# Fetching one gathered column of every fourth chunk row by row from the sync engine, with row addresses in registers

## What was changed

Every fourth chunk from chunk 5 on (5, 9, ..., 97: 24 chunks in each of the two layers) gathers only 15 columns on GpSimd. The sync engine fetches the 128 rows of column 15 with 128 DMAs of one row each, into one of three tiles `fetched`. It loads eight row numbers at a time from SBUF into registers and uses them as addresses; the numbers are multiplied by 32 once, ahead of the loop. When all 128 rows have landed and the chunk's `hs` tile is free, one more DMA (`deliver`) copies them from `fetched` into `hs`. The consumers wait for the gathers and, in such chunks, for `delivered` as well. In the plain sum the fetches come between the clears of `hd_rows`; in the tensor layer a quarter of them (32) is issued in each of four chunks, among the loads of `radial_t`.

```diff
+FETCHED = range(5, 2 * PAIRS, 4)
+FETCHERS, AT_ONCE = 3, 8
...
+                last_of = A["src"].rearrange("(p t c) -> c t p", p=EP, c=CH)[CH - 1]
+                sp.dma_start(fetch_at[:, :], last_of[FETCHED.start::FETCHED.step, :], allow_slow_non_contiguous=True).then_inc(fetch_in, 16)
...
+            def fetch(sp, n, first, end):
+
+                j = n % FETCHERS
+                if first == 0 and n >= FETCHERS:
+                    sp.wait_ge(delivered, 16 * (n - FETCHERS + 1))
+                for p in range(first, end, AT_ONCE):
+                    sp.reg_load(fetch_regs, fetch_at[n:n + 1, p:p + AT_ONCE])
+                    for r in range(AT_ONCE):
+                        at = sp.snap(fetch_regs[r], min_val=0, max_val=(NPAD - 1) * FEAT)
+                        sp.dma_start(fetched[j][p + r:p + r + 1, :], flat_h[bass.ds(at, FEAT)].unsqueeze(0)).then_inc(fetched_in[j], 16)
+
+            def deliver(sp, n):
+
+                j, t = n % FETCHERS, FETCHED[n]
+                sp.wait_ge(fetched_in[j], (n // FETCHERS + 1) * (16 * EP))
+                sp.dma_start(rows[t % 2][:, CH - 1, :], fetched[j][:, :]).then_inc(delivered, 16)
+
+            def here(eng, t):
+
+                missing = [f for f in FETCHED if f <= t and f % 2 == t % 2]
+                eng.wait_ge(gathered[t % 2], 16 * (CH * (t // 2 + 1) - len(missing)))
+                if t in FETCHED:
+                    eng.wait_ge(delivered, 16 * (FETCHED.index(t) + 1))
 
             def gather(pool, t, k, keep_step):
-                for g in range(CH):
+                for g in range(CH - 1 if t in FETCHED else CH):
...
-                for n in range(filled.shape[1] // FILL):
-                    sp.dma_start(filled[:, n * FILL:(n + 1) * FILL].rearrange("p (n r) -> p n r", r=zeros.shape[1]),
-                                 zeros[:, :].unsqueeze(1).to_broadcast([EP, FILL // zeros.shape[1], zeros.shape[1]])).then_inc(cleared, 16)
-                    sp.wait_ge(cleared, 16 * (n + 1))
+                pieces = filled.shape[1] // FILL
+                sp.wait_ge(scaled, 1)
+                for n in range(len(FETCHED)):
+                    if n < pieces:
+                        sp.dma_start(filled[:, n * FILL:(n + 1) * FILL].rearrange("p (n r) -> p n r", r=zeros.shape[1]),
+                                     zeros[:, :].unsqueeze(1).to_broadcast([EP, FILL // zeros.shape[1], zeros.shape[1]])).then_inc(cleared, 16)
+                    fetch(sp, n, 0, EP)
+                    sp.wait_ge(laid, FETCHED[n] - 1)
+                    deliver(sp, n)
+                    if n < pieces:
+                        sp.wait_ge(cleared, 16 * (n + 1))
...
-                turns(body)
+
+                body(0, 0)
+                body(1, 1)
+                part = EP // FETCHED.step
+                for t in range(2 * PAIRS):
+                    if t % 2 == 0 and t // 2 + 2 < PAIRS:
+                        body(t // 2 + 2, t // 2 % 2)
+                    n, slot = divmod(t - FETCHED.start + FETCHED.step - 1, FETCHED.step)
+                    if 0 <= n < len(FETCHED):
+                        fetch(sp, n, slot * part, slot * part + part)
+                        if t == FETCHED[n]:
+                            sp.wait_ge(copied_hs, t - 1)
+                            sp.wait_ge(prepared, t - 1)
+                            deliver(sp, n)
```

More of the change, by code:

```diff
@@ L212, in build @@
         base_src = [sb(top, f"base_src{n}", [NP, NB]) for n in range(LISTS)]
+        fetch_at = sb(top, "fetch_at", [len(FETCHED), EP], I32)
         lo_s = sb(top, "lo_s", [EP, COLS], BF16)
@@ L257, in build @@
         b_first = sb(top, "b_sd", [NP, 128])
-        edges_in = K.own("edges_in")
+        edges_in, fetch_in = K.own("edges_in"), K.own("fetch_in")
         with ExitStack() as st:
@@ L1603, in gather_rows @@
             gathered = [K.own(f"gathered{k}") for k in range(2)]
+            fetched = [sb(st, f"fetched{j}", [EP, FEAT]) for j in range(FETCHERS)]
+            delivered = K.sem("fetch_delivered")
+            fetched_in = [K.sem(f"fetched_in{j}") for j in range(FETCHERS)]
+            flat_h = tab_h.rearrange("n f -> (n f)")
+            def fetch(sp, n, first, end):
[16 more added lines that the diff above has]
+                    eng.wait_ge(delivered, 16 * (FETCHED.index(t) + 1))
             def gather(pool, t, k, keep_step):
-                for g in range(CH):
+                for g in range(CH - 1 if t in FETCHED else CH):
                     if g and g % 4 == 0:
@@ L1610, in gather @@
                                             bass.IndirectOffsetOnAxis(ap=src_i[:, t * CH + g:t * CH + g + 1], axis=0)).then_inc(gathered[k], 16)
-            return rows, gathered, gather
+            return rows, here, gather, fetch, deliver
+        fetch_regs = [top.enter_context(nc.sync.register(f"fetch_reg{r}")) for r in range(AT_ONCE)]
         MUL, HID, TPW = 8, 64, 256
@@ L1626, in build @@
         with ExitStack() as st:
-            rows, gathered, gather = gather_rows(st)
+            rows, here, gather, fetch, deliver = gather_rows(st)
             S = RowSums(st, sums)
@@ L1648, in build @@
                 "b3_in", "weights_in", "parts_in", "blank", "split", "cleared", "hots", "counted"))
-            laid, chain_v = K.sem("laid"), K.sem("chain_v")
+            laid, chain_v, scaled = K.sem("laid"), K.sem("chain_v"), K.sem("fetch_scaled")
+            fetch_f = sb(st, "fetch_f", [len(FETCHED), EP])
             block = st.enter_context(nc.Block())
@@ L1722, in _ @@
                             R.count_on(act, r, r % 2, q, RANKED - 1)
-                    K.wait(act, "act", gathered[k], p * (16 * CH) + 16 * CH, S.scanned, t)
+                    here(act, t)
+                    K.wait(act, "act", S.scanned, t)
                     nc.scalar.copy(S.message(k), rows[k][:, :, :].rearrange("p c f -> p f c")).then_inc(laid, 1)
@@ L1735, in _ @@
                 nc.vector.memset(ones_b[:, :], 1.0)
+                dve.wait_ge(fetch_in, 16)
+                c.step(nc.vector.tensor_copy(fetch_f[:, :], fetch_at[:, :]))
+                c.step(nc.vector.tensor_scalar(fetch_f[:, :], fetch_f[:, :], float(FEAT), None, ALU.mult))
+                nc.vector.tensor_copy(fetch_at[:, :], fetch_f[:, :]).then_inc(scaled, 1)
                 dve.wait_ge(b3_in, 16)
@@ L1940, in copy_hs @@
                 def copy_hs(t, k, i):
-                    K.wait(act, "act", gathered[k], (i + 1) * (16 * CH), taken, 4 * (t - 1))
+                    here(act, t)
+                    K.wait(act, "act", taken, 4 * (t - 1))
                     nc.scalar.copy(zz[k][:, :, 2, :], rows[k][:, :, 0:MUL]).then_inc(copied_hs, 1)
@@ L1987, in prepare @@
                 def prepare(c, t, k, i):
-                    K.wait(dve, "dve", gathered[k], (i + 1) * (16 * CH))
+                    here(dve, t)
                     hs = rows[k][:, :, 0:MUL]
```

## The computation

```python
h = jnp.maximum(_layernorm(x, axis=-1), 0.0)
x = x + segment_sum(h[src], dst, num_segments=12500)          # plain sum
h = jnp.maximum(_layernorm(x, axis=-1), 0.0)
hs_e = h[:, :8][src]                                          # tensor layer
hv_e = h[:, 8:].reshape(-1, 8, 3)[src]
tpw = silu(silu(edge_radial @ W1 + b1) @ W2 + b2) @ W3 + b3   # 256 weights of each edge
m0 = ALPHA * (einsum('eu,euw->ew', hs_e * sh0, W00) + INV_SQRT3 * einsum('eui,ei,euw->ew', hv_e, sh1, W110))
m1 = ALPHA * (einsum('eu,ei,euw->ewi', hs_e, sh1, W01) + einsum('eui,euw->ewi', hv_e * sh0, W10))
agg = segment_sum(concat([m0, m1]), dst, num_segments=12500) / sqrt(16)
x = x + concat([hs @ Ws, hv @ Wv]) / sqrt(8) + agg
```

## Where the time went without the edit

| what | before |
|---|---|
| device time, median of 3 runs | 9844.85 us (9843.81 to 9849.14) |
| profiled execution: its own time, its span | 9843.38 us, 9841.6 us |
| gathers into `hs` (L1609): number, busy, first and last start | 3136; 3010.2 us; 2853.4 to 6974.0 us |
| gathers into `hs`: idle before them, put down to issue | 937.8 us |
| busy over the span: PE, DVE, ACT, POOL | 4422.0, 6985.6, 3798.5, 7329.0 us |
| mean granted TensorE clock | 0.704 |

### Its profile

One profiled execution on the slowest core, in us unless ns is written; L12 is line 12 of the kernel. 1 busy time (PEld: TensorE's weight loads), 2 busy tenths in 40 slices (PEclk: granted clock), 3 DMA queues, 4 the chain that ended last, 5 costly groups with the idle time before them and its releaser, 6 DMA issues. The chain is left out here.

```text
span 9841.6 us, 84982 instructions
## 1 busy us (share of the span) xinstructions
PE 4422.0 (45%) x24874; PEld 2573.2 (26%) x25115; DVE 6985.6 (71%) x11023; ACT 3798.5 (39%) x6015; POOL 7329.0 (74%) x7495
## 2 busy tenths in 40 slices
PE   3345000006924777777467777777534444100002
PEld 2335000001213666666323333333211111000002
DVE  8986999559957444444369999999546766588862
ACT  0015443224602666666322222222124444377750
POOL 5777777778867777777777777777677777777767
PEclk6558555558955888888778888888667777555555
DMA  7213666443532111111111111111100111244432
GB/s 263 88 40 118 251 245 231 154 146 133 180 106 64 27 27 27 27 29 27 25 39 31 30 30 29 29 29 29 25 14 22 61 43 44 64 140 142 141 110 54
DMA packets 466545, 815.90 MB, mean 83 GB/s; under 512 B 229189, under 2 KB 326902, under 8 KB 415526
## 3 DMA queue, kind: packets, MB, share of 16 engines
q10 hardware_dynamic: 81600, 447.60, 11.8%
q0 software_dynamic: 236352, 156.57, 8.0%
q1 hardware_dynamic: 148134, 206.27, 6.3%
HBM read 402.58 MB, written 407.23 MB: 82 GB/s over the span
## 5 line engine op out<-in xcount | busy, mean ns | idle before, releaser
L1609 POOL DMA_INDIRECT hs<-tab_h,src_i x3136 | 3010.2, 960 | 990.4 <-issue 937.8
L1201 POOL DMA_INDIRECT en<-tab_s,src_i x1568 | 1490.7, 951 | 556.1 <-issue 476.5
L2314 POOL DMA_INDIRECT rows_src<-out_rows,pos x784 | 760.1, 970 | 238.8 <-issue 238.8
L2326 POOL DMA_INDIRECT hs<-tab_h,ptr x784 | 744.1, 949 | 239.1 <-issue 239.1
L1894 PE MATMUL tp_ps<-w_pair,x 128*128 128x512 f32 x1568 | 891.5, 651 | 13.0 <-DVE prod_b L2032 13.0
L1096 DVE SCALAR_TENSOR_TENSOR picked<-rank_ps,hot_hi 128x98 f32<-128x98 f32 x1568 | 312.3, 255 | 749.8 <-PE rank_ps L1001 732.0
L2339 PE MATMUL late_ps<-hot_col,hot_row 128*128 128x512 bf16 x1075 | 455.6, 440 | 602.5 <-DVE hot_col L2436 581.6
L997 PE MATMUL rank_ps<-place_sb,hot_t 128*128 128x98 f32 x3136 | 676.1, 327 | 0.0
L803 DVE TENSOR_TENSOR_SCAN sheld<-skeep,sheld 128x1088 f32<-128x1088 f32 (+1 forms) x196 | 378.0, 1929 | 323.1 <-ACT sheld L795 322.5
L835 PE MATMUL turn<-ident,tot 128*2 128x128 f32 x2 | 0.7, 372 | 1349.4 <-DVEq L861 1349.4
L2436 DVE TENSOR_SCALAR hot_col<-count_up,pos_late 128x784 bf16<-128x784 f32 x560 | 557.4, 1028 | 53.2 <-PE late_ps L2340 46.1
(11 more groups left out here) (402 smaller groups left out, 15082.2 us busy)
## 6 DMA issues: line engine op xcount, KB each, us to landing
sums<-rows ACTq DMA_DIRECT2D x98, 1088.0 KB, 4.2
sums<-rows ACTq DMA_DIRECT2D x147, 512.0 KB
ev_rows<-zeros ACTq DMA_DIRECT2D x16, 3136.0 KB
en_rows<-en SPq DMA_DIRECT2D x49, 1024.0 KB
raw<-ev_rows ACTq DMA_DIRECT2D x49, 1024.0 KB
en_back<-en_rows ACTq DMA_DIRECT2D x49, 1024.0 KB
r<-in_edge_attr_2x ACTq DMA_DIRECT2D x49, 1024.0 KB, 7.3
y_rows<-r ACTq DMA_DIRECT2D x49, 1024.0 KB
```

The lines of the kernel that those rows point to most:

```text
L1201: pool.indirect_dma_start(en[s][:, g, :], None, tab_s0, bass.IndirectOffsetOnAxis(ap=src_i[:, p * 2 * CH + g:p * 2 * CH + g + 1], axis=0)) ...
L1609: pool.indirect_dma_start(rows[k][:, g, :], None, tab_h, bass.IndirectOffsetOnAxis(ap=src_i[:, t * CH + g:t * CH + g + 1], axis=0)).then_i ...
L2314: pool.indirect_dma_start(rows_src, bass.IndirectOffsetOnAxis(ap=pos2[s][:, g:g + 1], axis=0), out_rows[s][:, g, :], None).then_inc(sent_r ...
L2326: pool.indirect_dma_start(rows[PTRS][s][:, g, :], None, tab_h3, bass.IndirectOffsetOnAxis(ap=ptr[:, i * CH + g:i * CH + g + 1], axis=0)).t ...
```

## Timing with the edit

Change in run time: +3.0%.

| what | before | after |
|---|---|---|
| device time, median | 9845.1 us (8 runs, 9843.81 to 9849.14) | 10138.93 us (8 runs, 10138.07 to 10140.17) |
| ratio after / before | | 1.0298, 95% interval 1.0287 to 1.0309 |
| plain sum, first to last tile copy starts | 2874.5 to 4821.3 us | 2873.8 to 4800.1 us |
| tensor layer, first to last tile copy starts | 4990.7 to 6976.3 us: 1985.6 us | 4967.0 to 7248.4 us: 2281.4 us |

The change costs 294 us. The profiled execution of the changed kernel took 10116.5 us, 22 us less than its median, so differences read from its trace come out that much smaller. The two layers go opposite ways. The last tile copy of the plain sum starts 21.2 us earlier; the tensor layer takes 2281.4 - 1985.6 = 295.8 us more.

What follows compares the result with a forecast made beforehand. The prediction took GpSimd's gathers to bound both layers: 48 gathers fewer at 1.25 us save 60 us, and with 2 us added back, 9845 - 60 + 2 = 9787 us, range 9772 to 9960 us.

Steps and rivals of the forecast that it cites:

- GpSimd's gathers bound both layers: In both layers, one gather every 1.25 to 1.28 us on GpSimd sets the time, so a gather less is time less.
- The sum of 60 us gained: 24 gathers fewer in each layer, 48 in all at 1.25 us, all on the path: 60 us less.
- The price of a row: On the sync engine, loads of 0.26 to 0.30 us plus an estimated 0.1 to 0.25 us: 0.4 to 0.55 us a row.
- it fits, with little to spare: 128 rows per four chunks stay off the path: 79 us less some 4 us allows 0.59 us a row.
- The delivery itself is ready while GpSimd still gathers the other 15 columns: In both layers, column 15's delivery is ready during the chunk's other 15 gathers; no separate time was given.
- The way to a slower kernel that the prediction named: Rows at 0.72 us make four chunks 96 us; the sync engine paces both layers: about 10,610 us; slower by over 0.2%: 0.25.

## Afterwards

### Why the prediction was wrong

**The main cause.** In the tensor layer the sync engine's queue held, in this order, a load that waits for TensorE to finish a chunk, then 64 row fetches, then the delivery for the chunk two further on, and those 35.2 us fell into a gap of about 20 us, once in every four chunks. That made the layer 295.8 us longer. Moving the load behind the delivery, with nothing else changed, turned a kernel 3.0% slower than before into one 0.4% faster (9779.8 us against 9826.3 us before on the same chip, where the changed kernel is estimated at about 10,119 us).

**That GpSimd's gathers bound both layers, so that fewer of them mean less time: right.** With the load moved, the tensor layer had 24 gathers fewer and took 1950.2 us between its first and last tile copy, against 1981.1 us with all gathers on GpSimd: 30.9 us for 24 gathers, 1.29 us each. With the change in the plain sum alone the kernel gained 17.8 us; 24 gathers at 1.25 us would be 30.

**The sum of 60 us gained: somewhat too large, and hidden.** What the mechanism gives where nothing is late is 46.5 us (9826.3 to 9779.8). Most of the missing part is in the plain sum, whose remaining gathers cost 1.260 us each and not 1.254.

**The price of a row, put at 0.4 to 0.55 us from loads of 0.26 and 0.30 us and an estimate for the registers that no row supported: right.** It was 0.513 to 0.519 us. A register load for eight rows is part of that: in one block the eighth DMA started at 5518.32 and the ninth at 5519.56 us, 1.2 us apart, while neighbours inside a group are mostly 0.41 us apart, so that a load of eight registers adds about 0.8 us, 0.1 us a register. The Trainium skill, in "Runtime: NRT & Kernel Launch", section "Instruction fetch mechanics", has about 200 ns a register for the load TENSOR_LOAD, also in bulk. The loads here come from SBUF and took half of that.

**The step that failed: "it fits, with little to spare".** The prediction compared the work of four chunks (128 rows and 4 us) with the time of four chunks (79 us), as if the sync engine could start a row whenever it was free. The total does fit: in the kernel with the load moved the engine still waits 244.8 us in that layer for TensorE, and the 24 deliveries come 80 us apart ((6881.5 - 5038.1) / 23). But in the kernel as changed it could not start. The order stood in the diff, where the loads of `radial_t` stay ahead of the rows of even chunks, and the load's wait for TensorE stood in the kernel before. The profile before shows that wait at 1868.1 us in 46 waits, most of the layer's 1985.6 us:

```profile
SPq L1857 <- PE tp_ps L1895: 1868.1, 46, 44.5
```

The engine was idle because it was tied to TensorE's progress, not because it could start work at any time. One period of the changed kernel is 35.2 us from the load to the delivery, 17.4 us until TensorE has finished that chunk and the next load goes out (5566.33), and 43.0 us for two more chunks, up to the load at 5609.30. Over the whole layer the deliveries come (7241.8 - 5077.3) / 23 = 94.1 us apart, where four chunks took 1985.6 / 97 x 4 = 81.9 us before. The difference of 12.2 us, 24 times, is 293 us, and the layer lost 295.8 us. The Trainium skill says in "DMA: Bandwidth & Descriptors", section "Anatomy of one DMA — SWDGE (gpsimd) path", that a semaphore wait takes place on the issuing sequencer before dispatch. The trace of the sync engine agrees: the 64 rows, which need nothing of TensorE, begin 1.3 us after the load, at 5515.06 and 5513.72.

**"The delivery itself is ready while GpSimd still gathers the other 15 columns": wrong in the tensor layer, right in the plain sum.** In the tensor layer ScalarE waited 502.5 us in 23 waits for the delivered column. In the plain sum, where no foreign wait stands between the 128 rows, the sync engine waited for the tile (167.1 us in 20 waits), and no engine waited for the column.

**The way to a slower kernel that the prediction named, 0.72 us a row and 10,610 us: the right side for the wrong reason.** Had the rate been the cause, the plain sum would have slowed as well, and the rows' order could not have mattered. It was also not contention: with the change in the plain sum, 3072 rows fetched in the tensor layer and not used left the time at 9809.6 us, against 9808.5 us without them.

**TensorE's clock followed the late column; what it cost on top is not separated.** The granted clock of 5500 to 6000 us, a mean over the two levels of 1.2 and 2.4 GHz, fell from 0.88 to 0.80, and with the load moved it is 0.88 again, though the same rows are fetched. From 5500 to 6500 us TensorE stood idle for 115.4 us before the multiplications into `tp_ps`, behind VectorE, which waited for the column; before the change it did not wait for VectorE there. These multiplications still took 595 ns at the median, but their mean rose from 648 to 713 ns, and VectorE waited 101.7 us for them where it had waited 76.4 us. Those 25 us are small beside the 219.8 us that ScalarE waited there for the delivered column.

### What to carry to other kernels

Before giving an idle engine a second job, read what ends its idle time, and list its instructions in order: a wait in the old job delays everything of the new job that stands behind it. Compare the burst between that wait and the result's deadline (35 us against 20 here), not only the sum of the work with the sum of the time. Put the instruction that waits longest behind the work that is wanted soonest, as far as its own deadline allows; here the load had more than a chunk to spare, and moving two lines was worth about 339 us.

### What the runs showed of the hardware that was not expected

- A one-row DMA of 128 bytes with a register address took the sync engine 225 ns, and the move of the address 29 ns; with the register load and the rest of the issue a row came every 0.51 to 0.52 us, in the plain sum and in the tensor layer alike.
- 6144 such fetches, with their landings, hardly touched the gathers: their median was 944 ns with the change and 947 ns before. But in the plain sum the mean step from one gather to the next rose from 1.254 to 1.260 us, and from 3400 to 4400 us the longest pause before a gather that is put down to issue was 2.5 us, where it had been 0.3 us. What makes those pauses was not tried.
- With the load moved, seven executions took 9776 to 9782 us and three 9813 to 9816 us, the latter at a mean granted clock of 0.695 to 0.698 against 0.702 to 0.704; what differs in them is open.
